# Node update inside the edge loop of a graph network, with paired edge counting and a clearing moved to ScalarE

**Trace summary.** One profiled execution on the slowest core, in us unless ns is written; L12 is line 12 of the kernel. 1 busy time (PEld: TensorE's weight loads), 2 busy tenths in 40 slices (PEclk: granted clock), 3 DMA queues, 4 the chain that ended last, 5 costly groups with the idle time before them and its releaser, 6 DMA issues. The chain is left out here.

```text
span 2555.6 us, 45436 instructions
## 1 busy us (share of the span) xinstructions
PE 2021.8 (79%) x11422; PEld 1489.4 (58%) x11458; DVE 1133.4 (44%) x3173; ACT 719.6 (28%) x1332; POOL 1490.1 (58%) x1495
## 2 busy tenths in 40 slices
PE   1777779898975888887895888887886788888885
PEld 0444444444544777676764676676774567667763
DVE  7999982334343333333334333333335333333334
ACT  2777753343342111111124111111114111111113
POOL 3233324232405777777755777777764777777773
PEclk9999999898987677878777877868777787776777
DMA  2000004242414444444424444445431544444441
GB/s 54 1 0 0 0 8 116 63 119 59 119 44 129 123 122 118 122 118 128 120 63 112 123 123 118 123 117 129 118 93 64 133 123 118 124 122 123 121 120 34
DMA packets 232214, 240.47 MB, mean 94 GB/s; under 512 B 76099, under 2 KB 197261, under 8 KB 232181
## 3 DMA queue, kind: packets, MB, share of 16 engines
q1 hardware_dynamic: 191407, 156.61, 22.5%
q0 software_dynamic: 39936, 81.87, 13.8%
q10 hardware_dynamic: 838, 1.60, 0.2%
HBM read 202.31 MB, written 37.62 MB: 94 GB/s over the span
## 5 line engine op out<-in xcount | busy, mean ns | idle before, releaser
L763 POOL DMA_INDIRECT shared<-src_table,idx x1248 | 1181.5, 947 | 409.5 <-issue 334.9
L792 ACT ACTIVATE shared<-bank,b_col 128x512 f32<-128x512 f32 x312 | 214.4, 687 | 1389.9 <-PE bank L823 1383.2
L823 PE MATMUL bank<-ident,shared 128*128 128x128 f32 x1248 | 307.3, 342 | 259.1 <-DMA shared<-src_table,idx 258.1
L833 PE MATMUL bank<-w,shared 128*128 128x128 f32 x2496 | 456.7, 343 | 0.0
L823 PEld LDWEIGHTS bank<-ident,shared 128*128 128x128 f32 x1248 | 201.4, 169 | 422.2 <-DMA shared<-src_table,idx 343.2
L833 PEld LDWEIGHTS bank<-w,shared 128*128 128x128 f32 x2496 | 420.7, 254 | 0.1
L852 PEld LDWEIGHTS bank<-shared 128*128 128x128 f32 x2496 | 402.2, 245 | 9.3
L852 PE MATMUL bank<-shared 128*128 128x39 f32 x2496 | 400.4, 320 | 3.6
L722 DVE TENSOR_TENSOR shared<-bank,b_neg 128x512 f32<-128x512 f32 x312 | 215.8, 692 | 297.2 <-PE bank L833 291.9
L692 DVE COPY idx<-src_sb 128x4 int32 (+1 forms) x312 | 64.4, 207 | 562.9 <-PE bank L823 551.2
L1134 PE MATMUL bank<-h_nm,wide 128*128 128x512 bf16 (+1 forms) x1458 | 294.1, 361 | 7.0 <-ACT h_nm L1046 5.4
(11 more groups left out here) (161 smaller groups left out, 1785.1 us busy)
## 6 DMA issues: line engine op xcount, KB each, us to landing
shared<-edge_table SPq DMA_DIRECT2D x312, 192.0 KB
shared<-dst_short SPq DMA_DIRECT2D x312, 117.0 KB
shared<-src_table,idx POOLq DMA_INDIRECT x1248, 2.5
edge_table<-x_nm SPq DMA_DIRECT2D x120, 128.0 KB, 2.4
shared<-dst_table SPq DMA_DIRECT2D x312, 29.2 KB
x_nm<-in_edge_q SPq DMA_DIRECT2D x15, 512.0 KB, 3.6
edge_table<-x_nm SPq DMA_DIRECT2D x120, 64.0 KB, 1.8
dst_table<-shared SPq DMA_DIRECT2D x18, 384.0 KB
```

Source lines behind the costliest of these rows:

```text
L763: pool.indirect_dma_start(out=rows[:, j, :], out_offset=None, in_=rows_of, in_offset=bass.IndirectOffsetOnAxis(ap=idx[:, j:j + 1].bitcast( ...
L792: act.activation(r1[:, k % 2, :], z[k % 2][:, :], ACT.Relu, bias=b1_col[:, 0:1]).then_inc(relu1_done, 1)
L823: last = pe.matmul(z[k % 2][:, t * P:(t + 1) * P], rows[:, k * TPC + t, :], ident[:, :], start=False, stop=(t == TPC - 1), is_transpose=True)
L833: last = pe.matmul(y[k % 2][:, t * P:(t + 1) * P], r1[:, k % 2, t * P:(t + 1) * P], w2[:, :], start=True, stop=True)
```

**Old kernel.**

| what | value |
|---|---|
| time, median of 3 runs | 2559.61 us (2558.85 to 2561.71) |
| the profiled execution | 2557.31 us, span 2555.6 us |
| busy: PE, DVE, ACT, POOL | 79%, 44%, 28%, 58% of the span |
| largest group: the gathers (POOL) | 1248 instructions, 1181.5 us busy |
| stages, us from the start | load 0 to 55, count 55 to 362, degree 362 to 384, GCN 384 to 790, then step and update: 790 to 1320 to 1380, to 1910 to 1975, to 2505 to 2555.6 |

**Task.**

```python
h = jnp.maximum(_layernorm(x), 0.0)
x = x + gcn(h)                      # three GCN layers, relu between them
h = jnp.maximum(_layernorm(x), 0.0)
for _ in range(3):                  # STEPS
    m = mlp(concatenate([h[src], h[dst], edge_attr]))      # 3 layers, relu after the first two
    agg = segment_sum(m, dst, num_segments=n)
    upd = mlp(concatenate([h, agg]))                       # 3 layers
    h = layernorm(h + upd) * ln_g + ln_b
x = x + h
# 3125 nodes of 128 features, 53125 edges sorted by dst
```

**Change tried.** The update phase is gone. Each message step is one phase: in iteration i of the edge loop the node update of block i - 3 runs, split over the slots; the last two blocks follow the loop. Tables, node buffers and sums exist twice and swap roles each step, the three steps are written out, and the windows are computed inside the step's phase. If some chunk's window begins below a node block that is already updated, or more than one pass is needed, a step is repeated with one more pass. In the count stage two neighbouring window columns share a 16-bit value (1 or 256), so the one-hot has 550 columns, not 1100. ScalarE clears the counts (GpSimd before), and SyncE issues the load of x.

```diff
-    KEYS = BLOCKS * CWIN
+    PAIRS = CWIN // 2
+    KEYS = BLOCKS * PAIRS
+    HALF = KEYS // 2
...
-                pool.memset(shared[:, :], 0.0).then_inc(pool_done, 1)
+                act.wait_ge(pool_done, 2)
+                act.activation(shared[:, :], ones[:, 0:1].to_broadcast([P, BLOCKS * COLS // 4]), ACT.Copy,
+                               scale=0.0).then_inc(counts_cleared, 1)
...
+                link(dve.tensor_copy(due[:, :], due_i[:, :, :].rearrange("p i k -> p (i k)")))
+                link(dve.tensor_tensor(due[:, :], lo_all[:, :], due[:, :], ALU.is_lt))
+                link(dve.tensor_reduce(late[:, :], due[:, :], AX.X, ALU.max))
...
-                        dve.tensor_scalar(key_onehot[:, k % 2, t, 0:KEYS], key_iota[:, 0:KEYS], key[:, at], None, ALU.is_equal)
+                        dve.tensor_scalar(key_onehot[:, k % 2, t, 0:KEYS], key_iota[:, 0:KEYS], key[:, at], key_value[:, at],
+                                          ALU.is_equal, ALU.mult)
...
-                        for h, (b, nb) in enumerate(THIRDS):
+                        for h in range(2):
                             for t in range(TPC):
...
-                    for h, (b, nb) in enumerate(THIRDS):
-                        ins = act.activation(sum_bytes[:, k % 2, b * CWIN:(b + nb) * CWIN], sums[k % 2][h][:, 0:nb * CWIN],
-                                             ACT.Copy)
-                    ins.then_inc(sums_copied, 1)
+                    act.activation(sum_pairs[:, k % 2, :].rearrange("p (h n) -> p h n", h=2), sums[k % 2],
+                                   ACT.Copy).then_inc(sums_copied, 1)
...
-        with nc.Fori(0, STEPS - 1) as _step:
-            step(last=False)
-        step(last=True)
+        def message_step(s):
+            old, new = s % 2, (s + 1) % 2
...
+            def iterations(eng, body, lag=LAG):
+                for i in range(lag + 1):
+                    body(i, i - lag if i >= lag else None)
+                with eng.Fori(0, ITERS - 2 - lag) as j:
+                    body(j + (lag + 1), j + 1)
+                body(ITERS - 1, ITERS - 1 - lag)
...
+            with nc.Fori(0, mp_passes):
+                with phase(f"mp{s}", gather=True) as block:
...
+                        # VectorE
+                        def iteration(i, n):
+                            for k in range(SLOTS + 2):
+                                if k < SLOTS and not is_last(i):
+                                    indices(i + 1, k)
+                                if k == 0 and n is not None:
+                                    hidden_of(n)
+                                if 1 <= k <= SLOTS:
+                                    relu2(i, k - 1)
+                                if k == 2 and n is not None:
+                                    sums_of(n)
+                                if k == 3 and n is not None:
+                                    keep(n)
+                                if k >= 2:
+                                    add_window(i, k - 2)
+                                    if not is_last(i):
+                                        prepare(i + 1, k - 2)
+                                if k == 2 and n is not None:
+                                    normalise(n)
+                            if n is not None and not last_step:
+                                parts_of(n)
...
+                        # TensorE
+                        def hidden1(i, n):
+                            pe.wait_ge(window_added, i * SLOTS + 2)
+                            if later(n) and not last_step:
+                                pe.wait_ge(left_ready, n)
+                                pe.wait_ge(src_rows_out, n)
+                            pe.matmul(hid1_sum[:, 0:width(n)], u1a[:, :], part(fm_old, n), start=True, stop=False)
+                            pe.matmul(hid1_sum[:, 0:width(n)], w3u1b[:, :], part(sums, n), start=False, stop=True
+                                      ).then_inc(product1_done, 1)
+                        def hidden2(n):
+                            pe.wait_ge(relued, n + 1)
+                            pe.matmul(hid2_sum[:, 0:width(n)], u2[:, :], hid1[:, 0:width(n)], start=True, stop=True
+                                      ).then_inc(product2_done, 1)
+                        def update(n):
+                            pe.wait_ge(hidden2_done, n + 1)
+                            for t in range(nodes_of(n)[1]):
+                                ins = pe.matmul(change[:, t * P:(t + 1) * P], hid2[:, t * P:(t + 1) * P], u3[:, :],
+                                                start=True, stop=True)
+                            ins.then_inc(product3_done, 1)
+                        def turn(n):
+                            pe.wait_ge(normalised, n + 1)
+                            for t in range(nodes_of(n)[1]):
+                                ins = pe.transpose(turned_rows[:, t * P:(t + 1) * P], norm[:, t * P:(t + 1) * P], ident[:, :])
+                            ins.then_inc(turned, 1)
+                        def products_of(n):
+                            pe.wait_ge(columns_ready, n + 1)
+                            for t in range(nodes_of(n)[1]):
+                                ins = pe.matmul(products[:, 2 * t * P:2 * (t + 1) * P], turned_now[:, t * P:(t + 1) * P],
+                                                w1ab[:, :], start=True, stop=True)
+                            ins.then_inc(products_ready, 1)
+                        def iteration(i, n):
+                            for k in range(SLOTS + 2):
+                                if k < SLOTS:
+                                    first(i, k)
+                                if k == 0 and n is not None:
+                                    hidden1(i, n)
+                                if 1 <= k <= SLOTS:
+                                    second(i, k - 1)
+                                if n is not None:
+                                    if k == 1:
+                                        hidden2(n)
+                                    if k == 2:
+                                        update(n)
+                                    if k == 3 and not last_step:
+                                        turn(n)
+                                    if k == 4 and not last_step:
+                                        products_of(n)
+                                if k >= 2:
+                                    summed(i, k - 2)
```

More of the change, by code:

```diff
@@ L26 @@
 U8 = mybir.dt.uint8
+U16 = mybir.dt.uint16
 I32 = mybir.dt.int32
@@ L39 @@
 DENSE_MAX = 120
+LAG = 3
 EPS = 1e-5
@@ L62, in gnn_program @@
     STEPS = 3
-    TB = -(-BLOCKS // 3)
-    THIRDS = [(b, min(TB, BLOCKS - b)) for b in range(0, BLOCKS, TB)]
-    KEYS = BLOCKS * CWIN
-    assert TB * CWIN <= CHUNK and COLS % 4 == 0 and CWIN % 4 == 0 and CWIN >= WIN + 3
+    PAIRS = CWIN // 2
+    KEYS = BLOCKS * PAIRS
+    HALF = KEYS // 2
+    assert KEYS == 2 * HALF and HALF <= CHUNK and COLS % 4 == 0 and CWIN % 4 == 0 and CWIN >= WIN + 3
     SRC_ON_DVE = 2
@@ L118, in gnn_program @@
         be_row = sb("be_row", [P, P])
+        be_c3_row = sb("be_c3_row", [P, P])
+        g_col = sb("g_col", [P, 1])
+        be_col = sb("be_col", [P, 1])
         b2_col = sb("b2_col", [P, 1])
@@ L149, in gnn_program @@
         pass_off = sb("pass_off", [P, 1])
+        step_off = sb("step_off", [P, STEPS])
+        due_i = sb("due_i", [P, ITERS, SLOTS], I32)
+        due = sb("due", [P, CHUNKS])
+        late = sb("late", [P, 1])
+        mp_pass_i = sb("mp_pass_i", [P, 1], I32)
         win_lo = sb("win_lo", [P, CHUNKS])
@@ L159, in gnn_program @@
         key = sb("key", [P, TILES])
+        key_value = sb("key_value", [P, TILES])
         deg_max = sb("deg_max", [P, 1])
@@ L239, in gnn_program @@
         r2 = carve([P, SLOTS, CHUNK])
+        h_nm2 = carve([P, BLOCKS, P])
+        agg2 = carve([P, COLS])
+        base = carve([P, 2 * P])
+        hid1 = carve([P, 2 * P])
+        hid2 = carve([P, 2 * P])
+        summed_h = carve([P, 2 * P])
+        norm = carve([P, 2 * P])
+        turned_now = carve([P, 2 * P])
+        out_rows = carve([P, 2, P])
+        src_rows = carve([P, 2, P])
+        dst_rows3 = carve([P, 2, 3 * P], BF16).rearrange("p b (s f) -> p b s f", s=3)
+        dst_left = carve([P, 2, P])
         edge_words = used
@@ L247, in gnn_program @@
         left_over = carve([P, 2, CHUNK])
-        t2 = carve([P, 4, CHUNK])
         used = max(used, edge_words)
-        assert BLOCKS == ITERS - 1
-        hidden = carve([P, NODES])
+        h_fm2 = dinv
+        bn2 = sb("bn2", [P, 2, 6])
+        mv2 = sb("mv2", [P, 2, 2])
+        rstd2 = sb("rstd2", [P, 2])
         XB = 5 * SPLIT // 2 // P
@@ L284, in gnn_program @@
         keys_ready = sem("keys_ready")
+        counts_cleared = sem("counts_cleared")
         counted = sem("counted")
@@ L315, in gnn_program @@
         gained = sem("gained")
+        kept = sem("kept")
+        windows_ready = sem("windows_ready")
```

(160 more changed lines are left out.)

439 lines of the change are left out of this document (361 added, 78 removed).

**Effect.** Run time went down by 6.6%.

The changed kernel takes 2392.05 us (median of 4 runs, 2387.70 to 2395.75) against 2559.33 us before: a ratio of 0.934, 95% interval 0.933 to 0.936. The profiled execution took 2393.84 us, its span is 2392.2 us, 163.4 us shorter than the 2555.6 us before.

What follows compares the result with a forecast made beforehand. GpSimd's gathers were taken to pace the message steps, TensorE close behind. Savings 84 + 30 + 5 + 60 + 8 - 15 = 172 us gave about 2387 us, range 2340 to 2440 us.

Steps and rivals of the forecast that it cites:

- GpSimd sets the pace at one gather per 1.25 us: Message steps: GpSimd issues gathers of 128 rows back to back, so a step's 416 gathers take about 520 us.
- The gap between steps: From one step's last gather to the next's first: 73.3 us shrink to some 31, saving 42 us twice, 84.
- The end behind the last step: Stretch behind the last message step: 50.6 us shrink to about 20, saving 30.
- the window phases dropped ahead of the first step: Before the first message step: dropping the windows phases gives 5 us.
- clearing the counts on ScalarE: Load stage: clearing on ScalarE instead of GpSimd shortens it by perhaps 8 us.
- The count stage saves 60: Key comparisons, 199.1 us for 1100 columns: 550 halve that at most; fixed parts and overlap leave 60 us saved.
- The update's six small products per iteration: Message loops, TensorE: six small fp32 products replace one, adding 65 us a step, fitting barely into roughly 97 idle us.
- the loops give back 15: Message loops: in-order waits between the six products sometimes make TensorE late, costing 5 us a step, 15.
- The prediction's way to a slower kernel: Update chain's in-order waits stall TensorE another 4 us per iteration beyond slack, costing 242 us, near 2615 us; slower 0.05.

**Why the prediction was right, and where its terms were off.**

The main cause of the gain is that the node update no longer stands between the edge loops: the time in which GpSimd has no gather to issue fell by 79.6 us in the two gaps between steps, and the stretch behind the last gather by 28.8 us, of 163.4 us in all, while the loops grew by 4.6 us. With the new counting and clearing but the update left as its own phase between the loops, the kernel took 2506.94 us; with the update merged as well, 2392.05 us. The second cause is the paired counting: the stretch to the first GCN matmul fell by 48.4 us, and with the paired counting undone alone the kernel took 2430.63 us.

Point by point, as the prediction put it:

- **GpSimd sets the pace at one gather per 1.25 us, and the gathers stay.** Right. A step's 416 gathers took 519 to 522 us before and after. With one gather in four left out, the first two steps fell to 392 and 390 us, the pace of the 312 that remain, and the kernel to 2015.69 us.
- **The gap between steps falls from 73 us to about 31, saving 84 in two.** Right: 32.9 us twice from start to start, or 31.7 us as the prediction counts, from the end of a gather and without the issue. The saving was 79.6 us, mostly since the 73 us were read at the second gap and the first was 3.6 us shorter (71.0 against 74.6 us from start to start). Of the new gap, the drain of the last chunks took 13 us (13 estimated), the update of the last two node blocks behind the loop 14.6 (12), and the last store, the barrier and the next step's start 5.2 (6).
- **The end behind the last step saves 30, the window phases dropped ahead of the first step 5, and clearing the counts on ScalarE shortens the load stage by 8.** Right: 28.8, 4.6 and 7.4 us. With the clearing alone put back on GpSimd the time rose by 10.5 us.
- **The count stage saves 60.** This term was mis-sized: 48.4 us. It priced a key comparison (the VectorE instruction that compares an edge's key with every column) as a fixed part plus columns, and passed over the multiplication by a second operand that the change adds to it. 1100 columns with one operand start 0.42 us apart, 550 with two operands 0.34, 550 with one operand 0.27. With the second operand left out the stretch of comparisons took 14.6 us less (230.0 instead of 244.6 us) and the kernel 2372.40 us; 48.4 and 14.6 together are 63 us, close to the 60.
- **The update's six small products per iteration, about 65 us a step, "fit, but barely" into 97 idle us of TensorE, and the loops give back 15.** This step failed: the loops gave back 4.6 us, and there was far more room. The size of the products was right: the groups of the update's products were busy for 66 us together in the first step (18 us for the one that the loop had before). But idle time at a granted clock of 0.76 (the share of full speed that TensorE was given, as a mean over the loop) is not a fixed store. With the added products the clock rose from 0.75 and 0.76 to 0.82 and 0.81 in the first two loops, and the older products took less time (the second message layer's 136.0 us in the first step, 149.3 before). So TensorE's busy time rose by only 4 to 8 us a step (429.9 and 431.0 us from first to last gather before, 434.0 and 439.1 after). In the third loop, where two of the products are missing, the clock stayed at 0.75 (0.76 before) and busy time rose by 15.5 us, from 429.0 to 444.6. With all of them issued twice the loops stayed at 520 us at 0.81 to 0.87 and the kernel took 2391.21 us; with a quarter of the gathers gone TensorE did a step's work in 350 busy us at 0.97. Counted at that clock it had, as an estimate, about 170 of 521 us to spare, not 97. The prediction's way to a slower kernel, in-order waits of the update that push TensorE beyond its slack, therefore did not come near: even twice the products did not lengthen the loop.

So the forecast of 2387 us lay 5 us from the median, and that closeness is partly luck: two misses of opposite sign, 12 us too much saved in the counting and 10 us too much given back for TensorE's lateness, nearly cancelled.

The rise of the clock with denser work agrees with the Trainium skill, "TensorE: Matmul & The Clock Gate", section "Part 1: The HAM clock gate", which says that the clock passes at one of two levels by how busy the engine has been recently; the rows here give only the mean over a stretch, 0.75 to 0.97.

**What to carry to other kernels.**

Find the engine whose train of work is never short, here GpSimd's gathers, and count the time in which that train stands still: work taken off those gaps and put beside the train is gained almost whole, as long as every other engine keeps up. Before calling TensorE nearly full, look at its granted clock: busy time at 0.76 overstates what the same work takes when it comes more densely. And price an instruction by the start-to-start spacing of instructions like it, with the same number of operands, not by its busy time.

**What the runs showed of the hardware.**

A conversion of 128x416 elements on VectorE took 17.75 us in the kernel before, beside two clearings on GpSimd of 16.99 and 2.79 us, and 0.80 us in the changed kernel, where the long clearing is gone from GpSimd. With that clearing alone put back it took 17.45 us and ended at 23.19 us, 0.2 us after the second clearing (22.95 us). The Trainium skill, "SBUF — State Buffer", section "SBUF: two separate sides", says that VectorE in a two-port mode and GpSimd share a port pair under an exclusive lock held for the whole instruction; that agrees with these times, though no row shows in which mode the conversion ran.

In the count stage, too, VectorE lengthens beside GpSimd: one VectorE instruction of a chunk ran beside GpSimd's addition of 128x275 elements in each of 94 chunks of the changed kernel, ended 0.05 to 0.17 us after it, and lasted 0.36 us longer than its like on average.

A second per-partition operand cost a comparison of 550 columns 0.06 us from start to start (medians 0.334 against 0.274 us); other widths were not tried.

The gathers hardly changed beside the extra work on VectorE: its busy time from first to last gather of the first step rose from 174.0 to 229.6 us, and the mean of one gather on GpSimd went from 947 to 950 ns.
